# Jumped-over padding on TensorE's instruction list in the fifth superround of each batch

**Profiler page.** How to read it: one execution, slowest core, us unless ns; L and a number is a source line. 1 busy time by engine, 2 the same in 40 slices (tenths; PEclk the granted TensorE clock), 3 DMA queues, 4 the chain that set the end, 5 groups by cost and what they waited for, 6 DMA issues and landing times.

```text
span 424.3 us, 8627 instructions
## 1 busy us (share of the span) xinstructions
PE 396.4 (93%) x3136; PEld 225.1 (53%) x3136; DVE 279.1 (66%) x648; ACT 294.2 (69%) x341; POOL 104.4 (25%) x115
## 2 busy tenths in 40 slices
PE   8888999999998999999999999999999999999994
PEld 7775543455554455555546455546554455652463
DVE  7645567287666776778766776778577547637555
ACT  3523698868885688857786688778785888687701
POOL 7173414100411026101620045102520051000411
PEclk9887999999999999999999999999999999999999
DMA  5399239912796339912994259922992099300321
GB/s 161 117 137 131 50 99 139 139 18 99 124 135 100 99 66 135 195 51 71 141 177 82 100 86 151 169 81 65 133 196 54 18 136 193 73 2 0 100 99 49
DMA packets 23057, 44.24 MB, mean 104 GB/s; under 512 B 3880, under 2 KB 6440, under 8 KB 22984
## 3 DMA queue, kind: packets, MB, share of 16 engines
q1 hardware_dynamic: 20768, 38.31, 52.7%
q0 software_dynamic: 1040, 3.70, 2.6%
q10 hardware_dynamic: 1200, 1.59, 2.5%
HBM read 14.17 MB, written 4.25 MB: 43 GB/s over the span
## 4 chain that ended last, share of the span: by engine, by line
PE 72%; DVE 15%; ACT 5%; issue 4%; DMA 2%; DVEq 0%; ACTq 0%; SPq 0%
PE work L1170 29%; PE o_acc L1078 22%; PE scores L1064 14%; ACT probs L530 4%; DVE y_qt L798 2%; DVE res L814 2%; PE scores L1106 2%; DVE x_t L613 2%; DVE x_t L612 2%; DVE o_n L756 1%; DMA y_q<-in_L_cond_k_weight_dram 1%; DVE y_q L770 1%; DMA x_res<-in_L_cond_u_weight_dram 1%; PE work L1255 1%; PE work L1474 1%
## 5 line engine op out<-in xcount | busy, mean ns | idle before, releaser
L530 ACT ACTIVATE probs<-scores 128x1024 f32<-128x1024 f32 x256 | 247.8, 1029 | 78.3 <-PE scores L1064 78.3
L1078 PE MATMUL o_acc<-probs,v_aug 128*32 128x512 f32 x1024 | 125.6, 598 | 1.0 <-DVE o_raw L735 1.0
L1064 PE MATMUL scores<-q_stack,k_stack 50*128 50x512 f32 x512 | 108.1, 454 | 10.6 <-ACT probs L530 8.5
L1064 PEld LDWEIGHTS scores<-q_stack,k_stack 50*128 50x128 f32 x512 | 44.3, 185 | 70.8 <-ACT probs L530 39.1
L1170 PE MATMUL work<-vs_w,x_t 64*128 64x512 f32 x384 | 56.8, 412 | 1.5 <-issue 1.4
L1078 PEld LDWEIGHTS o_acc<-probs,v_aug 128*32 128x32 f32 x1024 | 29.4, 109 | 54.0 <-issue 44.4
L1170 PE MATMUL work<-x_t,qk_w 64*128 64x512 f32 x336 | 48.4, 405 | 1.8 <-DVEq L819 1.7
L1170 PEld LDWEIGHTS work<-vs_w,x_t 64*128 64x128 f32 x384 | 37.2, 192 | 13.2 <-PE work L1170 4.5
L411 POOL TENSOR_TENSOR squares<-parts 128x512 bf16<-128x512 f32 x30 | 30.7, 1041 | 53.0 <-ACT parts L514 53.0
L369 POOL TENSOR_TENSOR rstd<-var_eps,half 128x4 f32<-128x4 f32 x8 | 8.3, 1042 | 135.2 <-DVE var_eps L631 132.8
L1170 PEld LDWEIGHTS work<-x_t,qk_w 64*128 64x128 f32 x336 | 30.9, 185 | 13.8 <-issue 5.0
(11 more groups left out here) (165 smaller groups left out, 443.8 us busy)
## 6 DMA issues: line engine op xcount, KB each, us to landing
q_stack<-parts SPq DMA_DIRECT2D x96, 128.0 KB, 5.9
k_stack<-parts SPq DMA_DIRECT2D x88, 128.0 KB, 7.5
x_res<-in_x_dram SPq DMA_DIRECT2D x8, 512.0 KB, 6.5
x_sb<-in_x_dram SPq DMA_DIRECT2D x7, 512.0 KB, 3.3
out_dram<-res POOLq DMA_DIRECT2D x7, 512.0 KB, 8.9
rows<-rows_dram SPq DMA_DIRECT2D x7, 384.0 KB, 3.4
rows<-in_cond_dram SPq DMA_DIRECT2D x8, 128.0 KB, 3.8
k_stack<-parts ACTq DMA_DIRECT2D x8, 128.0 KB, 9.8
```

Of the source, the lines that this page charges most:

```text
L530: nc.scalar.activation(probs[:, r % RING, pair:pair + 2, :], scores[:, pair:pair + 2, :], ACT.Exp).then_inc(exp_done, 1)
L1064: last = nc.tensor.matmul(scores[:, 2 * (u % 2) + e, :], k_stack[top:top + ROWS, t % 2, head, kt * P:(kt + 1) * P], q_stack[top:top + ROWS ...
L1078: last = nc.tensor.matmul(o_acc[DV * j:DV * (j + 1), :], v_aug[:, kt, 4 * g + j, :], probs[:, r % RING, 2 * (j % 2) + j // 2, :], start=(k ...
```

**Starting point.**

| what | before |
|---|---|
| time of the profiled execution / its span | 426.14 us / 424.3 us |
| mean granted TensorE clock | 0.982 |
| PE busy (share of the span) | 396.4 us (93%) |
| ACT busy | 294.2 us (69%) |
| DVE busy | 279.1 us (66%) |
| chain that ended last | PE 72%, DVE 15%, ACT 5%, issue 4%, DMA 2% |
| PE waits for "ACT probs" at the scores (L1064) | 8.5 us in 29 waits |
| instruction queues q8 / q14 | 29 packets, 0.48 MB / 20 packets, 0.16 MB |

**Computes.**

```python
x = x * s1[:, None, :]
x = (x - mu) * rsqrt(var + 1e-5)
q, k, v = heads(x @ q_weight.T * q_dc), heads(x @ k_weight.T * k_dc), heads(x @ v_weight.T * v_dc * s2)
attn = softmax(einsum('bhqd,bhkd->bhqk', q, k) * 16 ** -0.5)
out = einsum('bhqk,bhkd->bqhd', attn, v) @ w_weight.T * w_dc + skip @ u_weight.T * u_dc
q_lhs, q_rhs = round_to_int8(out / lhs_scale), round_to_int8(rhs / rhs_scale)
return x_in + (q_lhs @ q_rhs) * lhs_scale * rhs_scale
```

**Change tried.** One statement on TensorE's list, in every superround 4 that doesn't go to `alternating` (batches 0 to 6). Behind the older values, it puts in padding so that the next instruction stands at a set place in its block of 256 instructions: 145 in batch 0, 88 in batches 1 to 6. With `max_nops=0` the padding isn't run through but jumped over. No matmul, wait or transfer changes.

```diff
     SHIFT = 2 * 2 * 16
+    SLOT_OF_FILL = [145] + [88] * (B - 1)
...
                     values_of(r - LAG)
                     values_of(r - LAG + 1)
+                if i == 4:
+                    pe.addr_align(256, offset=SLOT_OF_FILL[t], max_nops=0)
                 behind_values(t, i)
                 if t > 0 and i == 0:
                     row_maxima(t, USES_BY[t - 1])
```

**Forecast.** TensorE was taken to bound the steady batches, so its instruction pauses count in full. 425.5 us less 3.5 for two pauses gives 422.0, plus 0.5 for seven jumps 422.5 us, range 420.8 to 427.5.

**After the run.** Change in run time: -1.2%.

With the change the kernel takes 422.46 us (median of 4 runs, 422.17 to 423.15), against 427.27 us for the kernel before (4 runs, 424.72 to 429.4): the ratio is 0.9878, 95% interval 0.9835 to 0.992. The runs of after lie within 1 us of each other, those of before within 4.7 us.

A forecast was written before the change was run, and what follows sets the result against it.

The forecast's parts named there:

- the new jumps: TensorE's list, the seven jumps over the padding: a free jump was held likelier, 0.5 us left for all seven.
- The 3.5 us for the pauses: Two of five batches, flag load to flag load: 47.7 and 47.4 us against 45.8 to 45.9, so pauses carry 1.9 and 1.6.
- What bounds the kernel there: Steady batches: TensorE, busy 93% of the span, 72% of the chain; a pause goes into the time unless slack absorbs it.
- refills after the jump over the unused arm: TensorE's waits of 1.38 us at 131.09 and 1.18 us at 222.36, read as instruction refills depending on the branch's place.
- the chances: Whole kernel: faster by over 1% 0.13, within 1% 0.72, slower by over 1% 0.15.
- The way to the other side: Batches 1 to 6 share one place; if bad, seven pauses of some 1.7 us replace two: plus 8.5 us, 434 us.

**Why the prediction was right in the main and short on the size.**

The time was forecast at 422.5 us and measured at 422.46 us: the pauses went and the new jumps cost nothing that is seen, which sets the time after. That the two agree so closely is partly luck. The 3.5 us for the pauses were read from an execution of 426.14 us and taken off a median of 425.47 us, 0.67 us lower, and 0.5 us were put back for jumps that turned out free; the two nearly cancel. How far before lay above the time after was judged too small.

**What bounds the kernel there.** The prediction said that a pause in TensorE's instruction list goes straight into the time. It does, and more than that: pauses of 1.38 and 1.18 us in the profiled execution of before made their batches 47.7 and 47.4 us long, and the same batches of after took 46.1 and 45.8 us.

**What the pauses are.** They were read as refills after the jump over the unused arm, set by the branch's place. That the place sets them holds. With the seven padding jumps kept and the branch moved to place 104 of its block, the kernel took 434.61 to 452.68 us in five runs, 1.040 times the kernel before (1.032 to 1.048). What is waited for, though, is not the jump's target: in the two batches with a pause the jump took 190 and 184 ns and TensorE ran on for 3.7 and 1.4 us before it stood still. It is the block behind that is late: its packet ended 1.6 us ahead of the moment at which TensorE went on. And the place matters because of what the DMA engines do at that moment, which the prediction didn't name. With the branch at 104 and the q and k stack loads (the transfers that fill the next batch's q and k tiles) cut to an eighth from batch 2 on, the pauses of those batches were gone (45.7 to 46.1 us a batch), and batch 1, whose loads were whole, still paused for 4.04 us. With the branch at place 16, where the jump also stays in its block but 100 instructions of it are left behind the target and not 12, the kernel took 423.62 us without a pause, with the DMA engines as full.

The main cause of the measured gain, then: in batches 2 and 4 the flag's branch jumped 140 instructions ahead inside one block of 256, near the block's end, while the DMA engines were full of stack loads (share 1.08 in the 6 us around the first pause). The next block's fetch ended too late, at 130.85 and 221.89 us, and TensorE stood still, in the profiled execution for 1.38 and 1.18 us. The change puts the branch of each batch where it leaves its block after 195 instructions and has 177 of the next ahead of it, and no pause is left.

**The new jumps.** They were put at 0.5 us in all. A jump takes 0.29 us on the sequencer and none of it is seen in the time: batches 3 to 6, with a jump in each, take 45.8 to 45.9 us, as good batches did before.

**What the pauses cost: the step that failed.** The term "together 3.5 us" was taken from one profiled execution, of 426.14 us, and set against the median of 425.47 us of three runs. That execution was one with short pauses. Profiled again, at 429.48 us, the kernel before lost 6.5 us in batches 2 and 4, and at 435.07 us 10.3 us. Three of these four longer pauses are followed by some microseconds in which TensorE's clock is granted at 0.50 to 0.57 in the mean, at or near its lower level of 1.2 GHz, which the short pauses of the first execution didn't bring. The kernel before stands at 427.27 us in the four runs of the comparison (and between 425.0 and 431.33 in 24 others, 428.78 in the median), so the change was worth 4.8 us in the median, and the ratio is 0.9878 (0.9835 to 0.992) where 0.9930 was forecast (422.5 over 425.47). The batches 2 and 4 account for the greater part of what before has over after: 3.2 of 3.7 us, 6.5 of 7.1 and 10.3 of 12.1 in its three profiled executions. With the size the chances missed: 0.72 were given to a change within 1% and 0.13 to a faster kernel by more, and the measured middle is 1.2% faster, though the interval reaches into both.

**The way to the other side.** The forecast was that a common bad place would cost 434 us, seven pauses at some 1.7 us each. Place 104 gave 434.61 us in its profiled run, and up to 452.68 in others. That the first agrees is luck: five of seven branches paid, and one of them 5.4 us for a pause of 3.38 us.

**The blocks.** The Trainium skill, on the page "Runtime: NRT & Kernel Launch", section "Instruction fetch mechanics", states that instructions come in blocks of 16 KiB, 256 of them, and that a taken branch to a block that isn't in the window of two forces a fetch of it and a stall. The rows agree on the size: the instruction queue moved 33 packets and 0.54 MB in after, 16 KiB each. Of the stall they show one case, the branch at place 126: one jump waited 847 ns in place of 369 to 381, for a block whose packet had started 1.8 us ahead of the jump; a fetch that the jump itself asked for no run here shows. The page says too that crossing a block's end is mostly hidden; for TensorE in after it was, at every end, while behind jumps that stay inside a block with the DMA engines full it was not, with up to 4.04 us.

**What to carry to other kernels.**

A pause for "issue" of a microsecond or more in a list that branches can be a late block of instructions: look for the instruction queue's packet beside it, and for what fills the DMA engines then. Either place the branch so that plenty of instructions run between a jump and the next block (177 here, at no cost that was seen), or keep heavy transfers away from it. A cost that depends on such a race varies from run to run, so read it from several executions; one profile gave 3.5 us here, where others gave 6.5 and 10.3.

**What the runs showed of the hardware that was not expected.**

- The fetch of an instruction block waits behind data. With the DMA engines idle, its packet started 1.0 us after the padding jump that entered the block before (150.7 to 151.7 in after); with the branch at 104 and full engines it started 2.2 us after the branch of batch 2, which stands 104 instructions into the block, and with the stack loads cut to an eighth 3.8 us ahead of that branch.
- TensorE went on 1.4 to 1.9 us after the packet's end: in the first profile of before the packets ended at 130.85 and 221.89, and the weights loads went on at 132.46 and 223.54.
- A taken branch mostly took 163 to 190 ns where its target was in the same block (at place 16 two of seven took 286 and 297) and 275 to 322 ns where it was in the next (369 to 381 with the branch at place 126, and once 847); one not taken took 63 to 88 ns.
- Pauses of 1.93, 2.30, 2.56, 3.38 and 4.04 us were followed by a granted clock of 0.50 to 0.64 in the next 4 us; those of 0.64 to 1.73 us and one of 2.03 us by 1.00.
